# Mask added by TensorE, row maxima alone on VectorE, and projections moved among the units, in a one-core transformer block

## The diff under test

A copy of the mask and of the identity is made in the rounded 32-bit type for TensorE (`mask_r`, `ident_r`). For each unit TensorE first writes the mask into both score banks (identity times mask, 384 columns each) and then accumulates the score products on top. VectorE replaces four fused mask-and-maximum instructions, which also wrote the masked scores to SBUF, by two plain row-maximum instructions over both banks. ScalarE's exponentials read the banks, so the banks are free for the unit after next when the exponentials have ended, and no longer when the maxima have. The projections move from steps 1, 2, 5, 6 to steps 1, 3, 4, 6, and VectorE's maxima now stand ahead of its projection evictions in a step.

```diff
-        PROJ_K, PROJ_Q = {1: 0, 5: 1}, {2: 0, 6: 1}
+        PROJ_K, PROJ_Q = {1: 0, 4: 1}, {3: 0, 6: 1}
...
                 if not (isinstance(g, int) and g * UN + u < 2):
-                    pe.wait_ge(s_ttr, g * UN + u - 1)
+                    pe.wait_ge(s_exp, g * UN + u - 1)
+                for r in (2 * pair, 2 * pair + 1):
+                    pe.matmul(ps[:, r, 0:3 * P], ident_r[:, :], mask_r[:, :], start=True, stop=False, skip_group_check=True)
...
-                                             start=part == 0, stop=part == 1, skip_group_check=True)
+                                             start=False, stop=part == 1, skip_group_check=True)
...
+            pe.wait_ge(s_maskr, 2)
             for u in range(3):
                 scores(0, u)
...
-                        w = p_sb[:, u % SR, o:o + (qt + 1) * P]
-                        last = act.activation(w, w, ACT.Exp, scale=SCALE,
+                        last = act.activation(p_sb[:, u % SR, o:o + (qt + 1) * P],
+                                              ps[:, 2 * (u % 2) + i, QK[qt]:QK[qt] + (qt + 1) * P], ACT.Exp, scale=SCALE,
                                               bias=nmax[:, u % SR, 2 * qt + i:2 * qt + i + 1])
...
+            act.wait_ge(s_const, 3)
+            act.activation(mask_r[:, :], mask[:, :], ACT.Copy).then_inc(s_maskr, 1)
+            act.activation(ident_r[:, :], ident[:, :], ACT.Copy).then_inc(s_maskr, 1)
             act.wait_ge(s_small, 16 * 5)
...
                 for qt in range(TB):
-                    w = (qt + 1) * P
-                    for i in range(2):
-                        j = 2 * qt + i
-                        last = dve.tensor_tensor_reduce(p_sb[:, u % SR, QB[qt] + i * w:QB[qt] + (i + 1) * w],
-                                                        ps[:, 2 * pair + i, QK[qt]:QK[qt] + w],
-                                                        mask[:, qt * P:qt * P + w], 1.0, FLOOR, ALU.add, ALU.max,
-                                                        rmax[:, u % SR, j:j + 1])
+                    last = dve.tensor_reduce(rmax[:, u % SR, 2 * qt:2 * qt + 2],
+                                             ps[:, 2 * pair:2 * pair + 2, QK[qt]:QK[qt] + (qt + 1) * P], AX.X, ALU.max)
...
             def group(g, last=False):
                 for u in range(UN):
+                    over, ahead = divmod(u + 3, UN)
+                    if not (last and over):
+                        masked(g + over, ahead)
                     if not last:
                         if u - 1 in PROJ_K:
                             k_low(g + 1, PROJ_K[u - 1], PROJ_BANK)
                         if u - 1 in PROJ_Q:
                             q_strips(g + 1, PROJ_Q[u - 1], PROJ_BANK)
-                    over, ahead = divmod(u + 3, UN)
-                    if not (last and over):
-                        masked(g + over, ahead)
```

More of the change, by code:

```diff
@@ L40 @@
 STR = P // GH
-FLOOR = -3.0e38
 EXP_MAX = 87.0
@@ L146, in adaln_block_kernel @@
         mask = sb("mask", [P, 3 * P], where=a1)
+        mask_r = sb("mask_r", [P, 3 * P], f32r, where=a1)
+        ident_r = sb("ident_r", [P, P], f32r, where=a1)
         zeros = sb("zeros", [P, TB, XW], where=a1)
@@ L152, in adaln_block_kernel @@
         k_parts = sb("k_parts", [P, 2, T], f32r, where=a1)
-        spare = sb("spare", [P, 2 * GH * T - (TB * XW - C) - (2 * 6 * P + C + 8)], where=a1)
+        spare = sb("spare", [P, 2 * GH * T - (TB * XW - C) - (2 * 6 * P + C + 8) - 4 * P - 32], where=a1)
         SR, TR = 4, 4
@@ L263, in adaln_block_kernel @@
         s_s = sem("s_s")
+        s_maskr = sem("s_maskr")
         s_ttr = sem("s_ttr")
```

## What the kernel has to compute

```python
# B, N, C = 4, 256, 256; H, D = 16, 16
h = layernorm(x) * (1 + ca) + sa
q, k, v = (split_heads(h @ W.T + b) for W, b in (Wq, bq), (Wk, bk), (Wv, bv))
scores = einsum('bhqd,bhkd->bhqk', q, k) * D ** -0.5
scores = where(key > query, -1e9, scores)          # the window of 384 is wider than N
x = x + ga * (softmax(scores) @ v) @ Wo.T + bo     # bo inside the gated part
h = layernorm(x) * (1 + cb) + sb
x = x + gb * (experts(h) + shared(h))
```

## Baseline

| | before |
|---|---|
| median of 3 runs | 436.95 us (434.76 to 438.79) |
| profiled execution, its own time | 430.11 us |
| its span in the trace | 428.3 us |
| TensorE matmul busy | 375.1 us (88%) |
| VectorE busy | 304.5 us (71%) |
| ScalarE busy | 236.0 us (55%) |
| mean granted TensorE clock | 0.96 of full |

### One profiled run, no edit

One profiled execution on the slowest core, in us unless ns is written; L12 is line 12 of the kernel. 1 busy time (PEld: TensorE's weight loads), 2 busy tenths in 40 slices (PEclk: granted clock), 3 DMA queues, 4 the chain that ended last, 5 costly groups with the idle time before them and its releaser, 6 DMA issues.

```text
span 428.3 us, 8587 instructions
## 1 busy us (share of the span) xinstructions
PE 375.1 (88%) x2808; PEld 323.1 (75%) x2808; DVE 304.5 (71%) x865; ACT 236.0 (55%) x516; POOL 110.8 (26%) x124
## 2 busy tenths in 40 slices
PE   4597888998888679999989998999999999999950
PEld 4484655665566468788868888999999999999950
DVE  4958568757777697727794267788888888888830
ACT  1345468757678363355413346666666666666720
POOL 5321251000000002000026606143434343433332
PEclk9999789989899989999989999999999999999995
DMA  8410620560000196298216234442423232323262
GB/s 238 192 51 1 171 79 2 169 227 2 0 2 2 16 385 252 59 428 334 99 32 253 101 41 84 79 62 49 65 49 70 49 66 44 73 41 73 33 148 25
DMA packets 21993, 44.39 MB, mean 104 GB/s; under 512 B 5340, under 2 KB 17884, under 8 KB 20672
## 3 DMA queue, kind: packets, MB, share of 16 engines
q1 hardware_dynamic: 14720, 32.22, 21.8%
q0 software_dynamic: 6832, 11.33, 14.2%
q10 hardware_dynamic: 416, 0.53, 0.3%
HBM read 33.48 MB, written 11.63 MB: 105 GB/s over the span
## 4 chain that ended last, share of the span: by engine, by line
PE 63%; DVE 20%; issue 6%; ACT 6%; POOL 1%; DMA 1%; ACTq 1%; DVEq 0%; POOLq 0%
PE ps L630 54%; DVE p_sb L1293 4%; PE ps L799 3%; PE ps L813 2%; DVE w_lo L1608 2%; ACT w_hi L1190 2%; DVE p_t L1303 2%; DMA wmod_first<-in_wmod 1%; ACT q_sub L1049 1%; DVE act_lo L1554 1%; DVE act_f L1540 1%; PE ps L922 1%; PE ps L786 1%; POOL acc L556 1%; DVE w_lo L1532 1%
## 5 line engine op out<-in xcount | busy, mean ns | idle before, releaser
L1608 DVE TENSOR_TENSOR w_lo<-w_raw,w_hi 128x768 fp32r<-128x768 f32 x72 | 69.0, 958 | 10.8 <-ACT w_hi L1190 8.1
L556 POOL DMA_INDIRECT acc<-y_out,of_slot x23 | 36.7, 1595 | 92.9 <-DVE y_out L1621 90.5
L1190 ACT ACTIVATE w_hi<-w_raw 128x768 fp32r x72 | 60.3, 837 | 0.0
L1058 ACT ACTIVATE p_sb<-p_sb,nmax 128x256 f32<-128x256 f32 (+1 forms) x128 | 47.5, 443 | 6.4 <-DVE nmax L1299 6.2
L1188 ACT ACTIVATE r_f<-ps 128x256 f32<-128x256 f32 (+1 forms) x75 | 25.1, 334 | 46.9 <-PE ps L630 44.7
L630 PE MATMUL ps<-xt_hi,w_hi 128*128 128x256 f32 x160 | 47.6, 297 | 1.6 <-DVE xt_lo L1520 0.9
L630 PE MATMUL ps<-xt_hi,w_lo 128*128 128x256 f32 x160 | 45.2, 283 | 0.0
L630 PE MATMUL ps<-xt_lo,w_hi 128*128 128x256 f32 x160 | 45.2, 282 | 0.0
L799 PE MATMUL ps<-ident,p_sb 128*128 128x128 f32 x192 | 29.5, 294 | 14.3 <-DVE p_t L1303 12.2
L1293 DVE CUSTOM_DVE_ANT_0 p_sb<-ps,mask 128x256 f32<-128x256 f32 (+1 forms) x128 | 37.9, 352 | 2.2 <-PE ps L786 0.9
L630 PE MATMUL ps<-xt_lo_odd,w_hi 128*128 128x128 f32 x140 | 38.6, 275 | 0.0
(11 more groups left out here) (246 smaller groups left out, 1010.5 us busy)
## 6 DMA issues: line engine op xcount, KB each, us to landing
w_raw<-in_experts SPq DMA_DIRECT2D x8, 1920.0 KB, 11.8
w_raw<-in_shared SPq DMA_DIRECT2D x2, 1920.0 KB, 9.3
slots_x<-zeros SPq DMA_DIRECT2D x8, 260.0 KB, 3.1
xg<-slots_x SPq DMA_DIRECT2D x8, 256.0 KB, 2.9
x_all<-in_x SPq DMA_DIRECT2D x4, 256.0 KB, 4.4
wmod_rest<-in_wmod SPq DMA_DIRECT2D x1, 1024.0 KB, 8.0
acc<-x_all SPq DMA_DIRECT2D x4, 256.0 KB, 12.2
acc<-y_shared POOLq DMA_DIRECT2D x1, 1024.0 KB
```

The lines of the kernel that those rows point to most:

```text
L556: pool.indirect_dma_start(acc[:, :], bass.IndirectOffsetOnAxis(ap=of_slot[:, block, AT_TOKEN - C:AT_TOKEN - C + 1].bitcast(i32), axis=0), ...
L1058: last = act.activation(w, w, ACT.Exp, scale=SCALE, bias=nmax[:, u % SR, 2 * qt + i:2 * qt + i + 1])
L1190: act.activation(w_hi[:, tile, :], next_weights(2, eid, tile), ACT.Copy).then_inc(s_wh, 1)
L1608: dve.tensor_tensor(w_lo[:, tile, :], next_weights(2, eid, tile), w_hi[:, tile, :].bitcast(fp32), ALU.subtract).then_inc(s_wlo, 1)
```

## Measured

Slower: a run takes 1.3% more time than it did.

| | before | after |
|---|---|---|
| median | 433.34 us (20 runs) | 437.40 us (20 runs) |
| ratio to before, 95% interval | | 1.0128 (1.0096 to 1.0160) |
| profiled execution, its own time | 430.11 us | 437.83 us |
| its span in the trace | 428.3 us | 435.7 us |
| first gating of the attention's output on VectorE begins | 140.79 us | 148.62 us |

The kernel is 1.3% slower. (The ratio compares only executions in the faster of two states that the kernels show, so it is not the quotient of the medians, which is 1.009.) The median before was 436.95 us over its first three runs; with 17 more it is 433.34 us. The last two lines of the table place the loss: in the two profiled executions all of it lies up to the end of attention, and what follows is only shifted.

The account below looks back on a forecast made before the run. TensorE was taken to bind the attention loop. From 436.95 us, 5.7 us saved over three groups and 2 us added for the mask elsewhere gave 433 us, range 427 to 439.

Parts of the forecast that it names:

- 5.7 us saved in three groups: Attention loop, first three groups: each falls from 27.7 to 25.8 us, 1.9 us saved a group.
- 2 us for the mask elsewhere: Mask products of the three opening units and the last group's five: 2.6 us, of which 2 lie on the path.
- moving the projections apart and putting maxima ahead of the evictions removes most of: Attention loop: the new projection steps and VectorE order remove most of 5.8 us a group outside TensorE's undisturbed bursts.
- the 5.8 us in a group: Group of 27.7 us less TensorE's bursts: read as a chain through TensorE, ScalarE and VectorE around the projections.
- 1.3 us of waits: Waits left in a group after the change, on top of a floor of 24.5 us.
- VectorE's 14.3 us idle in front of K's low part: Five VectorE waits for the low part, with the next maxima queued behind; TensorE was said to lack work later.
- bursts 21.9: TensorE's undisturbed scores, transposes, V products, transposes back and four projections in one group: 21.9 us together.
- the forecast of 25.8 us a group: Attention loop after the change: floor of 24.5 us with mask, plus 1.3 us of waits.
- The wait of K behind Q of the chunk before: Step 4: K of the second chunk follows Q of the first, whose low part lies behind maxima; most of 1.3 us.
- The mask on TensorE: 768 mask columns a unit, priced from the scores' rate: about 0.33 us a unit, 2.6 us a group.
- VectorE's shorter work: VectorE's shorter maxima in the attention loop: counted as nothing, because TensorE was taken to bind.
- The named way to the other side: Banks held until exponentials end delay scores in every projection step: 442 us; slower by over 1% had chance 0.17.

## Afterwards

### Why the prediction was wrong

The forecast was 433 us, 0.9% under the 436.95 us known then, from 5.7 us saved in three groups less 2 us for the mask elsewhere. The kernel takes 437.4 us against 433.34 us before, a ratio of 1.0128. The time lies within the range given, 427 to 439, the direction is wrong; slower by over 1% had a chance of 0.17. That the range held is luck: it was counted from a median before that was 3.6 us too high.

In what follows a group is one pass of the attention loop, and its times are those of the middle pass in one profiled execution. The change has two parts: the mask part (mask products on TensorE, plain maxima on VectorE, exponentials read from PSUM) and the move (the projections' new steps, and the new order on VectorE).

**The main cause is the order on VectorE: the maxima of the newest scores stand ahead of the projection's low part.** With that order alone put back, the kernel takes 1.0001 of the time before instead of 1.0128; with the projections' steps put back too it takes 0.981 (0.988 by the medians). With the steps alone put back it stays at 1.016. The whole move without the mask part costs 1.0%, and the kernel after without its mask products (and so without a mask) still takes 1.007. The path is seen in the trace: VectorE waits 8.7 us in the group in front of maxima whose scores TensorE issues behind the projection, while the low part of the projection's eviction, which could run once ScalarE has done the high part, lies behind them. K's low part begins 1.53 us after ScalarE's end, where it begins 0.15 us after it with the whole move undone; the transposes behind it wait 0.88 us. Q's begins 1.26 us after ScalarE's end, and the next projection, which needs the bank, starts 1.19 us late. TensorE's waits are 3.1 us in the group; with the order put back they are 1.7 us, the projection waits no more, and the group falls from 28.8 to 27.4 us. With the whole move undone it is 26.7 us.

**The step that failed: "moving the projections apart and putting maxima ahead of the evictions removes most of" the 5.8 us in a group in which TensorE was not in an undisturbed burst.** 1.3 us of waits were to be left; 3.1 us are. It read VectorE's 14.3 us idle in front of K's low part (60 to 120 us, two groups) as lost time. But TensorE hardly waited for that part: of its 3.0 us of waits in the group before, 2.8 were for the copy of the transposed weights and 0.2 for K's low part. And VectorE idles there because nothing can be done: with the whole move undone, K's high part is done at 81.30 us and the next scores at 81.40. There the low part starts at once, the bank is free, Q's burst covers the maxima, and TensorE goes on. In the new order VectorE spends the same idle time in front of work that comes later. A further 1.3 us of the 5.8 were no wait at all, but transposes and V products at a granted clock of 0.50 (1.51 us each in place of about 0.85); the forecast had no term for the clock. The group after ran at 1.00, so this came back and was spent elsewhere.

The forecast's own terms, with the sizes measured, give the group: bursts 21.9, mask 3.6 and waits 3.1 are 28.6 us, and it took 28.8; with the order put back, waits of 1.7 make 27.2, and it took 27.4. Of the 3.0 us by which the forecast of 25.8 us a group was short, 1.8 are waits and 1.0 is the mask.

**The wait of K behind Q of the chunk before** was foreseen: 1.3 us of waits left a group, "above all" this one. It measured 1.19 us in the middle group. What was not counted were the late copy of the transposed weights behind the low part (0.88 us), 0.6 us of waits for exponentials, and the first group, where the same wait was 2.57 us (1.4 us of it a hold of VectorE that the last section tells of) and the projection behind it took 2.79 instead of 1.64 us at the lower granted clock.

**The mask on TensorE** was priced at 0.33 us a unit, 2.6 us a group, and measured 0.35 us behind a projection and 0.55 us behind V products, about 3.6 us over the eight units of a group (an estimate, four of each). The Trainium skill, "TensorE: Matmul & The Clock Gate", section "Back-to-back issue gap", gives for a single product by itself a gap of N / 2.4 + 2.5 ns for N columns at the full clock; by an estimate from it, two products of 384 columns take 0.33 us. The trace agrees behind projections, and shows 0.2 us more behind V products. But what was wrong is also how the part was weighed: it was entered as a pure cost of about 10 us, with VectorE's shorter work counted as nothing "since TensorE binds". In the old schedule the whole part gains 1 to 2%. There the maxima of a unit take 1.03 us in the chain instead of 1.16, VectorE is busy 18.1 instead of 19.5 us in the middle group, TensorE waits 1.0 instead of 2.8 us for the copied weights, and the granted clock of that stretch is 1.00 instead of 0.94. TensorE did not bind so much that VectorE's time was free. Which of these makes how much of the gain was not separated.

**The named way to the other side**, banks held until the exponentials end, did not happen: TensorE waits 0.6 us for exponentials in the group, and the mask part alone, which holds the banks as long, gains. With the banks held only until the maxima end, and the fused instructions on VectorE again, the kernel is slower, 1.025 of before.

What stays open: with the order put back, the projections' new steps still leave 27.4 us a group where the old ones have 26.7; adjacent K and Q may let one burst cover the other's eviction, but no run isolated that, and TensorE's waits differ by only 0.2 us. The timed gap between those two kernels (1.0001 and 0.981) was timed on different chips, so its size is not sure. The profiled executions of the kernel before and of the one with the mask part alone have nearly the same span (428.3 and 428.7 us): the first is one of the quickest of its kernel, the second lost 2.0 us to a hold told of below. The gain of the mask part therefore rests on the timed runs and on the middle group, 26.7 against 27.5 us. The first groups say little of the order: 34.4 us after, 27.9 with the order put back, 32.9 with the whole move undone, at granted clocks of 0.85, 1.00 and 0.84.

### What to carry to other kernels

Idle time in front of an instruction is only lost if something behind it in the queue could have run; before reordering, look up when the inputs of the candidate arrive. On an engine that works in order, put first what frees a buffer that the bounding engine is waiting for, and let the work with later inputs follow. When a change has two parts, time each alone: here one gained 1 to 2% and the other cost 2 to 3% on top of it. And before counting a gap in the bounding engine's work as waiting, look at its granted clock there: here 1.3 of 5.8 us were work at half the clock.

### What the runs showed of the hardware

A small VectorE instruction was held for as long as a GpSimd instruction ran. In the kernel after, lines of the timeline, 57 to 63 us:

```profile
59.25 2.34 POOL L517 TENSOR_TENSOR y_gated<-ga_b,bo_b 128x1024 f32<-128x1024 f32 x1 [11.04 <-DMA cb_b<-rows_dram]
...
60.03 1.59 DVE L1302 TENSOR_SCALAR nmax<-rmax 128x4 f32<-128x4 f32 x1
```

The scaling of four maxima, SBUF to SBUF, takes 0.17 us at the median; here it ends at 61.62, 0.03 us behind GpSimd's product (59.25 + 2.34). With the mask part alone the same pair stands so:

```profile
58.49 2.35 POOL L517 TENSOR_TENSOR y_gated<-ga_b,bo_b 128x1024 f32<-128x1024 f32 x1 [10.42 <-DMA cb_b<-rows_dram]
...
58.66 2.21 DVE L1302 TENSOR_SCALAR nmax<-rmax 128x4 f32<-128x4 f32 x1
```

It ends at 60.87, again 0.03 us after GpSimd. In the kernel before, the scaling at 60.16 took 0.24 us and ended at 60.40, GpSimd's product at 60.38: the same hold, met at its last moment. All eight traces of this case show it there, with the held scaling ending 0.02 to 0.03 us behind a GpSimd instruction. A copy out of PSUM on VectorE in the same stretch was not held: the one at 58.48 in the kernel before, inside GpSimd's product (58.02 to 60.38), took its usual 0.55 us. The Trainium skill, "SBUF — State Buffer", section "Terms", says that VectorE and GpSimd share a port pair which is held for a whole instruction, so that the other blocks fully. The ends of these rows agree with it. How much time a kernel without that meeting would save was not tried.

The mask products cost less than their own time. In the kernel after they take about 3.6 us of a group; without them the middle group is 2.2 us shorter (26.62 against 28.80) and the whole kernel, by the medians, 2.4 us (435.05 against 437.40), for 32 units of 0.35 to 0.55 us. TensorE was idle 4.1 us in the group without them and 3.2 us with them, and the granted clock over an execution was 0.948 to 0.964 without and 0.968 to 0.983 with them. The kernel before had 0.948 to 0.964 as well, the one with the mask part alone 0.975 to 0.987. How much of the difference in time is the clock was not separated, and idle time alone does not tell it: TensorE was idle 3.3 us in the middle group before, at a clock of 0.94, and 3.2 us after, at 1.00.

In the kernel after, a projection at 62.4 to 65 us ran at a granted clock of 0.53 of full, nearly all of it at the lower level (1.2 of 2.4 GHz), and took 2.79 us in place of 1.64; TensorE had waited 2.57 us before it.
